# A decoder kernel's single attention: router logits as eight extra columns, scaled copies on another engine

## The diff under test

Four things, all around `cross_attention_and_tokens`:

1. The router's logits are no longer made from transposed tokens. Because a layer norm subtracts a mean and multiplies by one factor per token, logits are the token before its norm times a gate whose columns have had their mean taken out (`gate`, made once at the start of the stage, with gamma in it), times a factor per token, plus a bias per expert. The token before its norm is x plus the attention output; so eight columns are appended to the folded queries (x times gate, in the scores) and eight to the value weights and bias (attention output times gate). `transpose_n5`, `route_logits`, `tokens`, `copy_logits`, `n5`, `tokT` and the last, sixth stage of the pipeline go. `maxima` copies eight logit columns out of the scores, `add_out` adds eight columns of the attention output.
2. `route` multiplies all logits by the factor (`tok_scale`) and adds `gate_bias` before its first maximum.
3. The two scaled copies that remain (`fin` and x5 in place) move from VectorE to the end of ScalarE's step, as scale times input plus offset. VectorE makes the offsets (`minus`) and GpSimd puts the third factor beside the two others.
4. The query bias is added once for both halves of the tokens: two matmuls with 154 columns in place of four with 77.

The diff, cut to its core:

```diff
             def scores(b):
...
                 for t in range(NT):
                     for k in range(KD):
-                        nc.tensor.matmul(s_out[:, t], xT[:, k, t * P:(t + 1) * P], kq[:, k], start=k == 0, stop=False)
-                    for k in range(KD):
-                        last = nc.tensor.matmul(s_out[:, t], bq_rows[:, k], kT[:, k], start=False, stop=k == KD - 1)
+                        nc.tensor.matmul(s_out[:, t], xT[:, k, t * P:(t + 1) * P], kq[:, k], start=t == 0 and k == 0, stop=k == KD - 1,
+                                         skip_group_check=True)
+                for k in range(KD):
+                    last = nc.tensor.matmul(s_out[:, :, 0:S], bq_rows[:, k], kT[:, k].unsqueeze(1).to_broadcast([P, NT, S]),
+                                            start=False, stop=k == KD - 1, skip_group_check=True)
                 last.then_inc(s_done, 1)
...
-                    last = nc.tensor.matmul(ps_o[:, t], pT[:, t], v[:], start=True, stop=True)
+                    last = nc.tensor.matmul(ps_o[:, t, 0:D + E], pT[:, t], v[:], start=True, stop=True)
...
+            def gate_parts():
+                pe.wait_ge(gate_ready, 1)
                 for k in range(KD):
+                    nc.tensor.matmul(g_v, wvT[:, k], gate[:, k], start=k == 0, stop=k == KD - 1)
+                for k in range(KD):
+                    nc.tensor.matmul(g_bv[0:S], bv_rows[:, k], gate[:, k], start=k == 0, stop=k == KD - 1)
+                for k in range(KD):
+                    last = nc.tensor.matmul(g_bias, beta_rows[:, k], gateT[:, k], start=k == 0, stop=k == KD - 1)
+                last.then_inc(g_v_done, 1)
...
             pe.wait_ge(w_loaded, LOADED)
-            pe.wait_ge(bias_ready, 1)
+            pe.wait_ge(gated_ready, 1)
+            for k in range(KD):
+                last = nc.tensor.matmul(g_sum, ones[:], gated[:, k], start=k == 0, stop=k == KD - 1)
+            last.then_inc(g_sum_done, 1)
             transpose_x(0)
             project_k(0)
+            gate_parts()
             fold_q(0)
+            pe.wait_ge(g_v_ready, 1)
             project_v(0)
...
+            def x5_apply(b):
+                act.wait_ge(minus_ready, b + 1)
+                for t in range(NT):
+                    nc.scalar.activation(fin[:, b, t], res[:, b, t], ACT.Identity, scale=scale_n[:, 1, t:t + 1], bias=minus[:, 1, t:t + 1])
+                for t in range(NT):
+                    last = nc.scalar.activation(res[:, b, t], res[:, b, t], ACT.Identity, scale=scale_n[:, 2, t:t + 1],
+                                                bias=minus[:, 2, t:t + 1])
+                last.then_inc(x5_ready, 1)
...
                 if nxt:
                     copy_x(b + 1)
                     copy_kq(b + 1)
+                if x5:
+                    x5_apply(b - 2)
...
             def maxima(b):
                 dve.wait_ge(s_done, b + 1)
-                nc.vector.tensor_reduce(nmx[:], s_out, AX.X, ALU.max, negate=True).then_inc(max_ready, 1)
+                nc.vector.tensor_copy(logits[:, bass.ds(b * NT, NT)], s_out[:, :, S:S + E])
+                nc.vector.tensor_reduce(nmx[:], s_out[:, :, 0:S], AX.X, ALU.max, negate=True).then_inc(max_ready, 1)
...
                 for t in range(NT):
-                    nc.vector.scalar_tensor_tensor(res[:, b, t], ps_o[:, t], rinv[:, t:t + 1], res[:, b, t],
+                    raw = logits[:, bass.ds(b * NT + t, 1)].rearrange("p a e -> p (a e)")
+                    nc.vector.scalar_tensor_tensor(raw, ps_o[:, t, D:D + E], rinv[:, t:t + 1], raw, ALU.mult, ALU.add)
+                    nc.vector.scalar_tensor_tensor(res[:, b, t], ps_o[:, t, 0:D], rinv[:, t:t + 1], res[:, b, t],
                                                    ALU.mult, ALU.add).then_inc(res_ready, 1)
...
+            def x5_offsets(b, first):
                 dve.wait_ge(scale_ready, b + 1)
...
+                if not first:
+                    dve.wait_ge(x5_ready, b)
+                nc.vector.tensor_copy(tok_scale[:, bass.ds(b * NT, NT)], scale_n[:, 0])
+                nc.vector.scalar_tensor_tensor(minus[:], mv[:, 1, :, 0].unsqueeze(1).to_broadcast([P, 3, NT]), -1.0, scale_n[:],
+                                               ALU.mult, ALU.mult).then_inc(minus_ready, 1)
...
                 if x5:
-                    x5_apply(b - 2)
-                    dve.wait_ge(x5_ready, b - 1)
+                    x5_offsets(b - 2, first=att and b == 2 if isinstance(b, int) else False)
+                    dve.wait_ge(minus_ready, b - 1)
...
             dve.wait_ge(w_loaded, LOADED)
-            nc.vector.tensor_copy(bq_rows[:], bq[:].unsqueeze(2).to_broadcast([P, KD, P])).then_inc(bias_ready, 1)
+            nc.vector.tensor_tensor(gated[:], gateT[:], gammaT[:].unsqueeze(2).to_broadcast([P, KD, E]), ALU.mult).then_inc(gated_ready, 1)
...
+            dve.wait_ge(g_sum_done, 1)
+            nc.vector.scalar_tensor_tensor(gate[:], g_sum.unsqueeze(1).to_broadcast([P, KD, E]), -1.0 / D, gated[:],
+                                           ALU.mult, ALU.add).then_inc(gate_ready, 1)
+            dve.wait_ge(gate_ready, 1)
+            nc.vector.tensor_copy(kq[:, :, S:S + E], gate[:]).then_inc(bias_ready, 1)
...
# GpSimd, x5_scales
+                if not first:
+                    pool.wait_ge(x5_ready, b)
+                    pool.sem_inc(seen)
+                nc.gpsimd.tensor_copy(scale_n[:, 2], rstd[:, 1])
...
# route
+            then(nc.vector.tensor_tensor(logits[:], logits[:], per_tile(tok_scale), ALU.mult))
+            then(nc.vector.tensor_tensor(logits[:], logits[:], per_expert(gate_bias), ALU.add))
             then(nc.vector.tensor_reduce(top[:], logits[:], AX.X, ALU.max))
```

More of the change, by code:

```diff
@@ L1641, in sem @@
             return ctx.enter_context(nc.semaphore("E_" + name))
-        wqT, wk, wv, bq, bk, bv = (w[k] for k in ("wqT", "wk", "wv", "bq", "bk", "bv"))
+        wqT, wk, wv, wvT, bq, bk, bvc, bv = (w[k] for k in ("wqT", "wk", "wv", "wvT", "bq", "bk", "bvc", "bv"))
         bq_rows = sb("bq_rows", [P, KD, P])
+        bv_rows = sb("bv_rows", [P, KD, S])
+        beta_rows = sb("beta_rows", [P, KD, P])
+        gated = sb("gated", [P, KD, E])
+        gate = sb("gate", [P, KD, E])
         half = sb("half", [P, 2, NT])
@@ L1698, in steps @@
             with engine.Fori(3, B - 2) as b:
[L1699 to L1700 removed]
+                body(b, att=True, nxt=True, nxt2=True, sums=True, x5=True)
+            for b in range(B - 2, B + 2):
                 body(b, **parts(b))
@@ L1748, in body @@
                 if sums:
-                    x5_scales(b - 1, b + 2)
+                    x5_scales(b - 1, b + 2, first=not x5)
                 if nxt2:
@@ L1882, in copy_pT, with body @@
                 nc.scalar.activation(pT[:].rearrange("s t i -> s (t i)"), ps_p[0:S, 0:NT * P], ACT.Copy).then_inc(pT_ready, 1)
-            def tokens(b):
-                act.wait_ge(nT_done, b + 1)
-                for k in range(KD):
-                    last = nc.scalar.activation(tokT[:, k], ps_n[:, k], ACT.Identity, scale=gammaT[:, k:k + 1], bias=betaT[:, k:k + 1])
-                last.then_inc(tok_ready, 1)
-            def body(b, att, nxt, nxt2, sums, x5, tok):
+            def x5_apply(b):
[6 more added lines that the diff above has]
+                last.then_inc(x5_ready, 1)
+            def body(b, att, nxt, nxt2, sums, x5):
                 if nxt:
@@ L1894, in body @@
                     exponential(b)
-                if tok:
-                    tokens(b - 3)
                 if att:
@@ L2009, in load_experts, with route @@
     sp.dma_start(wo[:, u], wo_d[e].rearrange("(k p) n -> p k n", p=P)).then_inc(w_in[u], 16)
-def route(nc, ones, logits, before, table, capacity, xg, prefetch):
+def route(nc, ones, logits, tok_scale, gate_bias, before, table, capacity, xg, prefetch):
     NTILE, E = logits.shape[1], logits.shape[2]
@@ L2473, in program @@
             clear_used_semaphores(nc)
-            cross_attention_and_tokens(nc, res, ident, ctxT, w5, w5_loaded, logits, gammaT, betaT, gateT, x5_d, out)
+            cross_attention_and_tokens(nc, res, ident, ones, ctxT, w5, w5_loaded, logits, tok_scale, gate_bias, gammaT, betaT, gateT, x5_d, out)
         wi_d, wo_d = i["L1_ffn_wi"], i["L1_ffn_wo"]
@@ L2485, in prefetch_experts @@
                 load_experts(sp, wi, wo, w_in, wi_d, wo_d, e, e)
-        route(nc, ones, logits, before, table, CAPACITY, xg, prefetch_experts)
+        route(nc, ones, logits, tok_scale, gate_bias, before, table, CAPACITY, xg, prefetch_experts)
         moe_ffn(nc, ident, half, gammaT, betaT, table, x5_d, xg, wi, wo, w_in, wi_d, wo_d, out, CAPACITY)
```

104 lines of the change are left out of this document (43 added, 61 removed).

## The computation

```
# x: output of the fourth sublayer, layer-normed; c: context
q = x @ Wq + bq ; k = c @ Wk + bk ; v = c @ Wv + bv
attn = softmax(q @ k.T)
x5 = layernorm(x + attn @ v)                  # fifth sublayer
tokens = layernorm(x5) * gamma + beta         # input of the experts
logits = tokens @ gate_weight.T               # 8 experts, top 1, 512 places each
out = layernorm(x5 + weight * expert(tokens)) # tokens without a place: weight 0
```

## The kernel as it stood

| | us |
|---|---|
| median of 3 runs | 2580.32 (2579.85 to 2581.23) |
| the profiled execution, device time | 2581.53 |
| its span, first to last instruction | 2579.4 |
| TensorE busy | 2337.8 (91%) |
| VectorE busy | 1603.8 (62%) |
| ScalarE busy | 1102.1 (43%) |
| GpSimd busy | 875.9 (34%) |

### Its profile

How to read it: one execution, slowest core, us unless ns; L and a number is a source line. 1 busy time by engine, 2 the same in 40 slices (tenths; PEclk the granted TensorE clock), 3 DMA queues, 4 the chain that set the end, 5 groups by cost and what they waited for, 6 DMA issues and landing times. The chain is left out here.

```text
span 2579.4 us, 55940 instructions
## 1 busy us (share of the span) xinstructions
PE 2337.8 (91%) x20985; PEld 1606.7 (62%) x21080; DVE 1603.8 (62%) x3416; ACT 1102.1 (43%) x2397; POOL 875.9 (34%) x1231
## 2 busy tenths in 40 slices
PE   8988999999999997989999999999998799839996
PEld 6765666666666665556656666666665699726664
DVE  1227787777777776656666666666666499862222
ACT  2333333333333331236666666666665244402221
POOL 1111010111011110015566665666655355532342
PEclk9999999999999998989999999999999799859998
DMA  5100000000000000220000000000000022231330
GB/s 166 41 1 2 1 0 0 0 0 0 0 0 0 0 0 11 75 65 1 0 0 0 0 0 0 0 0 0 0 0 1 1 71 92 75 103 50 125 104 29
DMA packets 52744, 65.20 MB, mean 25 GB/s; under 512 B 5970, under 2 KB 45607, under 8 KB 52697
## 3 DMA queue, kind: packets, MB, share of 16 engines
q1 hardware_dynamic: 49624, 56.47, 6.8%
q0 software_dynamic: 3072, 8.07, 1.0%
HBM read 43.88 MB, written 20.97 MB: 25 GB/s over the span
## 5 line engine op out<-in xcount | busy, mean ns | idle before, releaser
L369 PE MATMUL B_ps_s<-B_xk,B_xT 128*32 128x308 f32 x4096 | 284.9, 424 | 12.8 <-ACT B_xk L504 12.8
L390 PE MATMUL B_ps_m<-B_wo,B_oT 128*128 128x256 f32 x1024 | 239.5, 387 | 2.1 <-ACT B_oT L523 2.1
L1513 DVE TENSOR_TENSOR D_att<-D_ps_s,D_dexp 128x1024 f32<-128x1024 f32 x128 | 154.5, 1207 | 131.9 <-ACT D_dexp L1331 122.4
L1083 POOL TENSOR_SCALAR_AFFINE_SELECT D_att<-D_att 128x1024 f32<-128x1024 f32 x128 | 139.9, 1093 | 259.7 <-DVE D_att L1513 259.7
L390 PEld LDWEIGHTS B_ps_m<-B_wo,B_oT 128*128 128x128 f32 x1024 | 190.5, 191 | 52.4 <-ACT B_oT L523 18.3
L491 ACT ACTIVATE B_prob<-B_prob 128x616 f32<-128x616 f32 x128 | 92.8, 725 | 300.3 <-DVE B_prob L602 300.3
L369 PEld LDWEIGHTS B_ps_s<-B_xk,B_xT 128*32 128x32 f32 x4096 | 124.4, 109 | 148.5 <-issue 26.1
L600 DVE TENSOR_REDUCE B_mx<-B_ps_s 128x8 f32<-128x616 f32 x128 | 101.1, 790 | 150.2 <-PE B_ps_s L369 150.2
L285 POOL TENSOR_TENSOR B_veps<-B_mv,eps 128x2 f32<-128x2 f32 x32 | 6.2, 194 | 537.3 <-DVE B_mv L584 537.3
L1091 POOL TENSOR_TENSOR D_orms<-D_oms,D_half 128x32 f32<-128x32 f32 x32 | 174.0, 5439 | 2.7
L1182 PE MATMUL D_ps_s<-D_q2T,D_kT 32*128 32x256 f32 x1024 | 146.7, 402 | 6.8 <-DVE D_att L1513 3.6
(11 more groups left out here) (297 smaller groups left out, 5155.5 us busy)
## 6 DMA issues: line engine op xcount, KB each, us to landing
res<-in_x SPq DMA_DIRECT2D x16, 512.0 KB, 3.3
x_d<-res SPq DMA_DIRECT2D x8, 1024.0 KB, 4.5
out<-E_fin SPq DMA_DIRECT2D x8, 1024.0 KB, 7.1
wi<-in_L_ffn_wi SPq DMA_DIRECT2D x8, 1024.0 KB, 4.9
wo<-in_L_ffn_wo SPq DMA_DIRECT2D x8, 1024.0 KB, 7.4
C_wgu<-in_L_ffn_gate_up SPq DMA_DIRECT2D x8, 512.0 KB, 3.5
C_wdn<-in_L_ffn_down_proj SPq DMA_DIRECT2D x8, 256.0 KB, 2.7
B_wqT<-in_L_xattn_WqT SPq DMA_DIRECT2D x1, 1024.0 KB, 11.8
```

Source lines behind the costliest of these rows:

```text
L369: last = nc.tensor.matmul(ps_s[u % 2][q * G:(q + 1) * G, g, 0:HQ * S], xT[:, par, k, (2 * u + g) * G:(2 * u + g + 1) * G], xk[:, par, k].r ...
L390: last = nc.tensor.matmul(ps_m[:, bank, 0:D], oT[:, m, t * P:(t + 1) * P], wo[:, m], start=m == 0, stop=m == MT - 1)
L1083: nc.gpsimd.affine_select(out=att[:, n % 2], in_=att[:, n % 2], compare_op=ALU.is_ge, fill=0.0, base=0, pattern=[[0, HT], [1, P]], channel ...
L1513: nc.vector.tensor_tensor(att[:, n % 2].rearrange("p h i -> p (h i)"), ps_s[:].rearrange("p a n -> p (a n)"), dexp[:, n % 2], ALU.mult).th ...
```

## Expected

TensorE and VectorE both full bound the loop; then a 5.73 us ring. Loop -22.2, before it +3.0, behind it -2.5, routing +1.4: -20.3 us from 2581.53 gives 2561.2, median forecast 2560, range 2547 to 2574.

## Measured

Change in run time: -1.1%.

The changed kernel takes 2553.27 us (median of 4 runs, 2550.59 to 2555.43) against 2580.78 for the kernel before beside it (2579.85 to 2584.18): 27.5 us less by the medians, and a ratio of 0.9888, 95% interval 0.9876 to 0.9900. The forecast was 2560, so the sign and the mechanism held, and the gain came out 7 us larger. The profiled execution took 2550.59, with a span of 2548.7.

A forecast was written before the change was run, and what follows sets the result against it.

The forecast's parts named there:

- Two full engines, a ring behind them: Attention loop: TensorE and VectorE full at 6.49 us a step; once relieved, a chain through three engines holds 5.73.
- The ring's terms: Loop step, values through additions, norm_apply, maxima, exponentials and transposes back to values: terms summing to 5.73 us.
- the constant step: Second step (b = 1), without fifth-layer scaling or tokens: 5.62 us between maxima, values to add_out 1.21.
- Small operations: Three small VectorE operations on the ring at 0.10 us each; by the skill 0.133 each and a step of 5.83.
- First to last maxima: Attention loop: first step stays 7.0 us, 30 steps of 5.73, so 178.9 against 201.15, -22.2 us.
- Before the loop: Stage start to first maxima: gate work and 12 passes ahead of fold_q, +3.0 us, bounds 1.5 and 4.5.
- Behind it: Last maxima to the stores: batch 30's scaling goes to ScalarE, earlier aggregates; -2.5 us, bounds -1 to -3.5.
- ScalarE: Four scalings of 1.6 to 2.3 us covered by its idle piece; rival that it becomes the bound: 2602 us, chance 0.02.
- GpSimd: GpSimd's loop from aggregates to scales grows from 3.97 to 4.8 us a step, still under 5.73.
- TensorE's loop: Rival: TensorE's own work decides, small operations hide, step 5.35 to 5.43 us, total 2550; chance 0.14.
- Addresses: Rival: each small instruction with an address from b costs 0.35 us, step 6.48, total 2582; chance 0.07.
- The clock: Rival: TensorE waits about 0.9 us a step, granted clock drops to 0.50; all cold 2690 us; chance 0.05.

The follow-up runs named there:

- The two edits of the kernel before: Kernel before with query bias added once: 2577.93 us; with four scalings (`fin`, x5) moved to ScalarE: 2578.07; with both: 2566.96; kernel before: 2580.78.
- the small additions moved off the ring: Changed kernel with the two small multiply-adds of logits moved from add_out to behind the next maxima: 2547.18 us, ratio 0.9871 to the kernel before.
- the run with four more scalings: Changed kernel with four more 256-column scalings a step on ScalarE, into a buffer nobody reads: 2588.81 us, ratio 1.0032 to the kernel before.
- one pair of kernels: Small additions off the ring plus maxima ahead of norm_apply: 2554.18 us; the same with GpSimd staging batch 1's context before keeping its residual: 2547.29 us.
- bias per half: Changed kernel with the query bias added for each half again, four matmuls of 77 columns: 2558.98 us, ratio 0.9918 to the kernel before.

## Looking back

### Why the prediction was right, step by step

- **Two full engines, a ring behind them**: right. The two edits of the kernel before show the first, alone and together; the sum of the starts and the small additions moved off the ring show the second.
- **The ring's terms**: values to the first addition was 1.23 (2106.41 to 2107.64), not 1.39. This is the term that was mis-sized. I took 1.36 from the loop of before, in which VectorE was still busy until 2133.36, 1.19 after the start of values, and then idle for 0.17 of "issue"; where it waits for values and the small addition stands first, the 1.21 of the constant step holds, and 0.02 for the columns. The small additions cost 0.14 and 0.13 in place of 0.10 each. Additions to norm_apply 1.13 and norm_apply to the copy 0.64 are as forecast; the copy 0.09, maxima to exponentials 0.34, exponentials to transposes 0.77, transposes to values 1.13. Sum 5.60 against 5.73.
- **Small operations**: the Trainium skill ("VectorE: DVE Perf Modes", section "The TRN2 errata — SBUF-src ops pay a fixed extra latency per instruction") gave an estimate of 0.133 for each. From start to start the additions measured 0.14 and 0.13, nearer to it than my 0.10 (each is 0.22 to 0.23 long); the copy's 0.09 is below both. The step of 5.83 that went with it did not come, because the error in the term above was larger.
- **First to last maxima**: 4.8 us more than forecast. Of these 3.7 are 29 steps of 0.13, 0.65 the first step and 0.5 the last one (5.24). I left the first step at 7.0 and it took 6.39: the clock rose earlier in it (mean 0.88 against 0.74), which the forecast did not foresee, so this part is luck. So is it that the errors ahead of the loop and behind it, 0.8 and 0.4, partly cancel.
- **Before the loop** +2.2, within the bounds of 1.5 to 4.5. The way to the first statistics is 1.4 longer (1.6 forecast); the 12 gate passes took 2.2 (2028.25 to 2030.42) where I had 2.6. **Behind it** -2.1 against -2.5, **routing** +1.45 against +1.4, by the two passes at 0.72 and 0.73 apart.
- **ScalarE** (four scalings from 2106.80 to 2108.87, 2.07, within 1.6 to 2.3, and 2.56 until the keys, 2.4 estimated) and **GpSimd** (waits 0.9 a step for VectorE's aggregates, which leaves about 4.7 for its loop, 4.8 forecast) stayed covered.
- **Rivals**: TensorE's loop is the next one, at about 5.34 where I had 5.35, but did not decide. Addresses did not cost 0.35 a small instruction. The clock stayed at 1.00 in the loop with TensorE idle for 0.5 us a step (62.62 of 69 us busy), less than the 0.9 that I took. By the run with four more scalings, ScalarE has room for up to 0.23 us more a scaling.
- The medians differ by 27.5, the stage accounts for 25.4 in the profiles, and the remaining 2 are within the variation ahead of the stage.

### What to carry to other kernels

When two engines are full in a loop, an edit on either may be worth next to nothing alone (0.00 and 0.03 us a step here) and more with the other (0.30 together): judge them together, and measure each as one taken back from the whole. Behind full engines look in an unrolled or reduced step for the ring that shows once they have time, and sum it start by start, with rows in which the waiting engine really waits. Every instruction between a wait and the value that the next engine needs is on the ring; moving two small ones behind it gave 5 to 6 us more.

### What the runs showed of the hardware

- With the wide addition first behind the wait for values, it started 1.23 us after values in the unrolled steps, where b is a constant, and 1.34 in the loop, where b is in a register: 0.11 us more. With the small addition first, whose address depends on b too, it was 1.23 in both. Whether the register's address is the cause, and why the one pays and the other not, stays open.
- With a wait of 2.00 us on TensorE while the granted clock was 0.50, the clock stayed there until about 2051 us, where without the wait it rose at 2040, and the wait cost 5.94 us in all, three times its length. That is one pair of kernels, and the rise also moved without such a wait (the first step with bias per half, mean 0.71).
- The Trainium skill ("TensorE: Matmul & The Clock Gate", section "HAM oscillation — how this bites in real kernels") warns that waits between bursts of matmuls can throttle TensorE again and again. In this loop its waits of 0.4 to 0.6 us each did not: the clock held 1.00. The wait of 2.00 us came while the clock was still low.
